# Two attention loops joined into one pipeline of 16 items, and a choice of tokens by counting greater probabilities

## The edit

The causal loop and the last loop become one sequence of steps without hardware loops: the first item of the last loop enters as the new item of the step in which the last causal item is in the middle. The choice is made for one or two sequences at a time. TensorE transposes each expert's column of probabilities, broadcast over 128 columns, so that each partition holds the whole row of 256; VectorE subtracts its own token's probability, compares with a tie table and counts; a token with fewer than 128 greater ones is chosen. The ranks of a sequence are spread over the steps 4 to 14. GpSimd issues six gathers, sums the first sequence, issues two more, sums the second, and issues the rest. The first item of the token loop is woven with the folding of the second matrix. `w2` is loaded early into the tile H, and the sums and splits of `w1` and `w2` into high and low halves move into the token loop, from GpSimd to VectorE in part.

```diff
...
-        GROUP_SEQS = ((0, SEQS - 2), (SEQS - 2, SEQS))
-        flat = lambda c: c[:].rearrange("p a b -> p (a b)")[0:(SEQS - 2) * EXPERTS, 0:TOKENS]
-        tops, chosen = [flat(pos), flat(ln1w)], flat(ln1b)
-        top8 = [sb(f"top8{i}", [(SEQS - 2) * EXPERTS, 8]) for i in range(2)]
-        MS = sb("MS", [P, HALVES, SEQS, EXPERTS])
-        GS = sb("GS", [P, HALVES, SEQS, EXPERTS])
+        ROUTE_GROUPS = ((0, 1), (1, 3), (3, 5), (5, 7), (7, SEQS))
+        UP = 2.0 ** 60
+        tie = ln1w[:].rearrange("p a b -> p (a b)").bitcast(BF16)[:, 0:HALVES * TOKENS].rearrange("p (h t) -> p h t", h=HALVES)
+        spare = [(ln1b, 0), (ln1b, TOKENS), (ln1b, 2 * TOKENS), (ln1w, HALVES * TOKENS)]
+        above = [t[:].rearrange("p a b -> p (a b)").bitcast(BF16)[:, at:at + TOKENS] for t, at in spare]
+        RANK = sb("RANK", [P, HALVES, EXPERTS])
+        own = sb("own", [P, 2, HALVES, EXPERTS + 2])
+        both = sb("both", [P, 2, HALVES, EXPERTS + 2])
+        MG = sb("MG", [P, 2, HALVES, SEQS, EXPERTS])
+        MS, GS = MG[:, 0], MG[:, 1]
...
+        def groups_at(offset, j):
+            return [g for g, (a, b) in enumerate(ROUTE_GROUPS) if b + 1 + offset == j]
+        def ranks_at(j):
+            if 4 <= j <= 9:
+                return [divmod(j - 4, 2)]
+            return [(j - 7, 0), (j - 7, 1)] if 10 <= j <= SEQS + 6 else []
+        def rank_count(n, part):
+            return 2 * n + part + 1
+        def rank_bank(n, part):
+            return 3 if part and n >= 3 else 0
...
-            for t in range(SEQS * HALVES):
+            def gather(t, landed):
                 pool.indirect_dma_start(X[:, t, :], None, d["emb"],
-                                        bass.IndirectOffsetOnAxis(ap=idx[:, t:t + 1], axis=0)).then_inc(rows_first if t < 2 * HALVES else rows_in, 16)
+                                        bass.IndirectOffsetOnAxis(ap=idx[:, t:t + 1], axis=0)).then_inc(landed, 16)
+            def embed(n, s):
+                nc.gpsimd.tensor_tensor(ys[s][:, :, 0:DIM], tiles(X, n), pos[:], ALU.add).then_inc(a_y.sem, 1)
+            for t in range(2 * HALVES):
+                gather(t, rows_first[t // HALVES])
+            for t in range(2 * HALVES, 3 * HALVES):
+                gather(t, rows_in)
             pool.wait_ge(dve_consts, 7)
+            pool.wait_ge(ld_pos, 16)
+            for n in range(2):
+                pool.wait_ge(rows_first[n], 16 * HALVES)
+                embed(n, n)
+                if n == 0:
+                    for t in range(3 * HALVES, 4 * HALVES):
+                        gather(t, rows_in)
+            for t in range(4 * HALVES, SEQS * HALVES):
+                gather(t, rows_in)
...
+            for i in range(SEQS + 2):
+                soon, _, mid, back, last = items(i, 5)
+                if i == 1:
+                    tok_end()
+                if i == 2:
+                    ties()
+                causal_step(soon, mid, back, last, entry=(i - SEQS, i % 2) if i >= SEQS else None)
+            for i in range(2, SEQS + 4):
+                soon, _, mid, _, last = items(i, 5)
+                ffn_step(soon, mid, last, tail=(SEQS - 1, 1) if i == 2 else None, rows=(SEQS - 4 + i, i % 2) if i < 4 else None)
...
+            def tok_first():
+                tok_step((0, 0), None, None, None, None)
+                folded(1, VO, 2, DIM)
...
+            def second_layer():
+                dve.wait_ge(ld_w2, 32)
+                nc.vector.tensor_tensor(w2ab[:, 0], w2ab[:, 0], w2ab[:, 1], ALU.add).then_inc(pre_ffn, 1)
+                for h in range(HALVES):
+                    nc.vector.tensor_tensor(b2[:, h], b2ab[:, 0], b2ab[:, 1], ALU.add).then_inc(pre_ffn, 1)
+            def second_layer_low():
+                dve.wait_ge(weights_hi, 3)
+                nc.vector.scalar_tensor_tensor(w2l[:], w2ab[:, 0, 0:HT], WS, w2h[:], ALU.mult, ALU.subtract).then_inc(pre_ffn, 1)
+            for t in (own, both):
+                nc.vector.memset(t[:], 0.0)
+            def first_layer_low():
+                dve.wait_ge(weights_hi, 7)
+                nc.vector.scalar_tensor_tensor(w1[:, 2], w1_raw[:, 0], WS, w1[:, 0], ALU.mult, ALU.subtract).then_inc(pre_ffn, 1)
+                nc.vector.scalar_tensor_tensor(w1[0:TAIL + 2, 3], w1c_raw[0:TAIL + 2], WS, w3_hi[0:TAIL + 2], ALU.mult, ALU.subtract).then_inc(pre_ffn, 1)
...
+            def rank(n, part):
+                dve.wait_ge(tiles_set, 9 + 1 + HALVES)
+                dve.wait_ge(rows_made, rank_count(n, part))
+                if rank_count(n, part) > 1:
+                    dve.wait_ge(ranked, rank_count(n, part) - 1)
+                for i, e in enumerate((2 * part, 2 * part + 1)):
+                    row = bank(rank_bank(n, part))[:, i * TOKENS:(i + 1) * TOKENS]
+                    for h in range(HALVES):
+                        k = nc.vector.scalar_tensor_tensor(above[i * HALVES + h], row, PR[:, h, n, e:e + 1], tie[:, h], ALU.subtract, ALU.is_gt,
+                                                           accum_out=RANK[:, h, e:e + 1])
+                k.then_inc(ranked, 1)
+                if part:
+                    dve.wait_ge(ranked, rank_count(n, part))
+                    chosen = own[:, 0, :, 0:EXPERTS]
+                    link(nc.vector.tensor_scalar(chosen, RANK[:], CAP - 0.5, None, ALU.is_lt))
+                    link(nc.vector.scalar_tensor_tensor(own[:, 1, :, 0:EXPERTS], PR[:, :, n, :], 1 / UP, chosen, ALU.mult, ALU.mult))
+                    link(nc.vector.tensor_tensor(both[:, :, :, 0:EXPERTS], own[:, :, :, 0:EXPERTS], own[:, :, :, 1:EXPERTS + 1], ALU.add))
+                    nc.vector.tensor_tensor(MG[:, :, :, n, :], both[:, :, :, 0:EXPERTS], both[:, :, :, 2:EXPERTS + 2], ALU.add).then_inc(routed, 1)
+            def ranks(j):
+                for n, part in ranks_at(j):
+                    rank(n, part)
...
+            def causal_step(j, S, chunks, new, mid, back, last):
                 if last:
-                    n, s = last
-                    dve.wait_ge(S["x3"].sem, S["x3"].done(n))
-                    row_stats(lambda h: x3[s][:, h], bsr4[s], rv4[s], EPS_FFN, C_["bn"], C_["ag"], C_["ve"], C_["rs"], n)
-                first_choice(back, SEQS - 1, 2)
+                    ffn_stats(*last)
                 if back:
-                    n, s = back
-                    dve.wait_ge(S["pj"].sem, S["pj"].done(n))
-                    dve.wait_ge(S["base"].sem, S["base"].freed(n))
-                    nc.vector.tensor_tensor(h2[s][:], bank(3)[:, 0:2 * DIM].rearrange("p (a b) -> p a b", a=2), tiles(H, n), ALU.add).then_inc(S["h2"].sem, 1)
+                    add_projection(*back)
+                ranks(j)
                 if new:
                     split_queries(S, *new)
+                for g in groups_at(1, j):
+                    choice_probs(g)
                 if new:
                     split_keys(S, *new)
                 if back:
-                    n, s = back
-                    dve.wait_ge(S["h2"].sem, S["h2"].done(n))
-                    row_stats(lambda h: h2[s][:, h], bsr3[s], rv3[s], EPS_ROW, S["bn3"], S["ag3"], S["ve3"], S["rs3"], n)
-                if mid and isinstance(mid[0], int) and mid[0] == SEQS - 1:
-                    choice_probs(0)
+                    projected_stats(*back)
                 if new:
                     first_heads(S, *new)
-                if new:
-                    maxima(S, CAUSAL1, *new, range(len(CAUSAL1)))
-                first_choice(mid, SEQS - 1, 0)
+                    maxima(S, chunks, *new, range(len(chunks)))
...
+            for j in range(SEQS):
+                new, mid, back, last = items(j, 4)
+                if j == 1:
+                    tok_end()
+                causal_step(j, B_, CAUSAL1, new, mid, back, last)
+            _, mid, back, last = items(SEQS, 4)
+            causal_step(SEQS, C_, FULL, (0, 0), mid, back, last)
...
+            for j in range(1, SEQS + 2):
+                new, mid, back = items(j, 3)
+                ffn_step(j, new, mid, back, tail=(SEQS - 1, 1) if j == 1 else None, rows=(SEQS - 3 + j, (j + 1) % 2) if j < 3 else None)
...
+            def tok_first():
+                tok_front1(0, 0)
+                pe.wait_ge(fold_set, 1)
+                tok_queries(0, 0)
+                pe.wait_ge(ld_fold, 64)
+                fold_weights(2, 2, 0, DIM, (0,))
+                tok_scores(0, 0)
+                fold_weights(2, 2, 0, DIM, (1,))
+                pe.wait_ge(fold_set, 2)
+                tok_values(0, 0)
...
+            def rank_rows(j):
+                for n, part in ranks_at(j + 1):
+                    g = [a <= n < b for a, b in ROUTE_GROUPS].index(True)
+                    pe.wait_ge(probs_made, g + 1)
+                    for i, e in enumerate((2 * part, 2 * part + 1)):
+                        for h in range(HALVES):
+                            k = nc.tensor.transpose(bank(rank_bank(n, part))[:, i * TOKENS + h * P:i * TOKENS + (h + 1) * P],
```

(178 more changed lines are left out.)

465 lines of the change are left out of this document (202 added, 263 removed).

## The computation

```python
def _L0_tok_ref(...):
    y = emb[x] + pos_encoding(...)
    q, k, v = y @ Wq + bq, y @ Wk + bk, y @ Wv + bv
    a = softmax(einsum('bsh,bth->bst', q, k)) @ v @ Wo + bo
    y = layernorm2d(y + a, ln1_w, ln1_b)
    f = gelu((y @ W1 + b1) @ W2 + b2)
    return layernorm2d(y + f, ln2_w, ln2_b)
def _L0_ffn_ref(...):
    probs = softmax(einsum('bnc,ec->bne', x, w_router))
    gate, idx = top_k(swapaxes(probs, 1, 2), cap)          # cap = 128 of 256
    dispatch = one_hot(idx, N)
    combine = dispatch * gate[..., None]
    y = norm(x) * gamma1 + beta1
    xg = einsum('becn,bnd->becd', dispatch, y) * in_mask   # expert e: the first 24, 48, 96, 192 columns
    h = einsum('becn,becf->bnf', dispatch, xg @ w1.T + b1)
    ...                                                    # 12-head full attention beside gelu, then w2
    z = einsum('becn,beco->bno', combine, (yg @ w2.T + b2) * out_mask)
    return x + z[..., :C] + z[..., C:]
h = _L0_tok_ref(x, ...)
h = h + _L0_attn_ref(_layernorm(h), ...)                   # causal, 12 heads of 16
h = h + _L0_ffn_ref(_layernorm(h), ...)
```

## The kernel as it stood

| | |
|---|---|
| median of three runs | 533.88 us |
| profiled execution | 532.78 us (span in the trace 531.0 us) |
| PE (TensorE matmul) busy | 423.6 us, 80% |
| DVE (VectorE) busy | 332.9 us, 63% |
| ACT (ScalarE) busy | 266.4 us, 50% |
| POOL (GpSimd) busy | 223.8 us, 42% |
| chain that ended last, by engine | PE 57%, DVE 16%, issue 9%, ACT 9%, POOL 5%, DMA 2% |

### Its profile

How to read it: one execution, slowest core, us unless ns; L and a number is a source line. 1 busy time by engine, 2 the same in 40 slices (tenths; PEclk the granted TensorE clock), 3 DMA queues, 4 the chain that set the end, 5 groups by cost and what they waited for, 6 DMA issues and landing times.

```text
span 531.0 us, 11193 instructions
## 1 busy us (share of the span) xinstructions
PE 423.6 (80%) x4112; PEld 315.1 (59%) x4120; DVE 332.9 (63%) x743; ACT 266.4 (50%) x404; POOL 223.8 (42%) x345
## 2 busy tenths in 40 slices
PE   0788898886556899999997823497999999999895
PEld 0666786875434556765575513264586775867664
DVE  4003578787665687878878766878875574654601
ACT  0012345554154356645664642174947749477580
POOL 3711134455745255456643563404245153421423
PEclk9979899896678999999999655788999999999988
DMA  4910200000000110110014001101101011010001
GB/s 165 355 38 14 107 0 1 0 1 20 20 1 2 21 22 1 22 20 20 0 21 157 1 2 20 21 1 22 21 1 36 1 36 26 9 35 16 2 16 31
DMA packets 23581, 17.33 MB, mean 33 GB/s; under 512 B 18322, under 2 KB 22516, under 8 KB 22900
## 3 DMA queue, kind: packets, MB, share of 16 engines
q1 hardware_dynamic: 22772, 15.22, 10.5%
q0 software_dynamic: 768, 1.57, 0.9%
HBM read 11.02 MB, written 1.57 MB: 24 GB/s over the span
## 4 chain that ended last, share of the span: by engine, by line
PE 57%; DVE 16%; issue 9%; ACT 9%; POOL 5%; DMA 2%; POOLq 0%; ACTq 0%; DVEq 0%; SPq 0%
PE PS L1122 45%; PE PS L1274 6%; ACT PT L680 4%; DVE QS L960 4%; PE PS L1155 4%; POOL X L439 2%; PE PS L1349 2%; DVE QT L951 2%; DVE QS L925 1%; ACT QS L659 1%; DMA X<-in_emb,idx 1%; DVE ON L974 1%; DVE bs L824 1%; DVE top L1007 1%; POOL PT L490 1%
## 5 line engine op out<-in xcount | busy, mean ns | idle before, releaser
L960 DVE TENSOR_REDUCE QS<-PS 128x4 f16<-128x1024 f32 (+2 forms) x88 | 100.0, 1178 | 42.2 <-PE PS L1122 41.1
L680 ACT ACTIVATE PT<-PS 128x1024 f32<-128x1024 f32 (+1 forms) x88 | 84.3, 995 | 35.3 <-PE PS L1122 35.3
L1122 PE MATMUL PS<-QT 64*128 64x256 f16 (+1 forms) x768 | 63.9, 265 | 13.6 <-ACT PT L680 6.5
L587 POOL TENSOR_TENSOR fold<-H,fold 128x512 f16<-128x512 f32 x24 | 27.2, 1164 | 86.1 <-ACT H L780 86.1
L1122 PEld LDWEIGHTS PS<-QT 64*128 64x128 f16 x768 | 24.6, 95 | 51.1 <-issue 23.3
L1122 PE MATMUL PS<-PT,VA 128*32 128x256 f32 (+1 forms) x768 | 50.4, 372 | 3.5 <-POOL PT L513 2.1
L1274 PE MATMUL PS<-ident,QS 128*128 128x128 f16 x576 | 39.4, 225 | 14.7 <-DVE QS L925 10.6
L1274 PEld LDWEIGHTS PS<-ident,QS 128*128 128x128 f16 x576 | 35.0, 101 | 19.0 <-ACT QS L659 9.8
L447 POOL TENSOR_TENSOR rstd<-rv,half_neg 128x2 f32<-128x2 f32 x24 | 16.8, 701 | 64.8 <-DVE rv L857 64.2
L597 ACT COPY OT<-PS 96x512 f32<-96x512 f32 x16 | 9.3, 581 | 60.6 <-PE PS L1155 60.6
L513 POOL TENSOR_SCALAR_AFFINE_SELECT PT<-PT 128x1536 f32<-128x1536 f32 x16 | 24.8, 1550 | 29.1 <-ACT PT L680 28.6
(11 more groups left out here) (166 smaller groups left out, 924.9 us busy)
## 6 DMA issues: line engine op xcount, KB each, us to landing
fold<-in_fold_l SPq DMA_DIRECT2D x2, 1158.0 KB, 5.6
PT<-in_w SPq DMA_DIRECT2D x1, 2016.0 KB, 7.8
fold<-in_w SPq DMA_DIRECT2D x1, 1536.0 KB, 6.3
out<-h SPq DMA_DIRECT2D x8, 192.0 KB, 2.1
fold<-in_fold_r SPq DMA_DIRECT2D x1, 1152.0 KB
PT<-in_wqkv SPq DMA_DIRECT2D x1, 576.0 KB, 15.2
xT<-XS SPq DMA_TRANSPOSE x32, 2.5
X<-in_emb,idx POOLq DMA_INDIRECT x16, 6.5
```

The source lines that it names most:

```text
L587: nc.gpsimd.tensor_tensor(hidl[s][:, ks], hidf[:, ks], hidh[s][:, ks], ALU.subtract).then_inc(S["hl"].sem, 1)
L680: nc.scalar.activation(dst, pair_view(6 - 2 * (k % 2), nh // 2, w), ACT.Exp, scale=SCALE).then_inc(S["exp"].sem, 1)
L960: nc.vector.tensor_reduce(dst, pair_view(2 * (k % 2), nh // 2, w), AX.X, ALU.max, negate=True).then_inc(S["max"].sem, 1)
L1122: return nc.tensor.matmul(out, l, r, start=start, stop=stop, skip_group_check=free)
```

## Timing with the edit

Run time went down by 0.89%.

The changed kernel takes 530.16 us (median of 20 runs, 525.02 to 534.53) against 534.25 us before; the ratio is 0.9911, 95% interval 0.9881 to 0.994. The forecast was 511 us. The profiled execution of the changed kernel is its fastest: 525.02 us, span 523.2 us. So the differences between the two profiled executions add up to 7.8 us, more than the 4.1 us between the medians. The ratio leaves out the four of the twenty runs that took over 1.5% more than the fastest; the median is of all twenty.

A forecast was written before the change was run, and what follows sets the result against it. The prediction took TensorE to bound the kernel from the eviction of causal item 1 on, with the rhythm broken between the loops. Its sum: 533.9 - 37.5 - 6 + 10.6 + 6 + 4 = 511 us, range 501 to 522.

The forecast's parts named there:

- Joining the loops: Between causal and last loop: 79.9 us between evictions of raw heads becomes 42.3 us, removing about 37.5 us.
- The opening: At the start: sums between the gathers start the first item some 10 us earlier; 6 us counted as gain.
- The 4 us of the weights: In the token loop: weight preparation moves onto VectorE, which is on the chain of waits there; adds 4 us.
- The ranks: In the full steps: 64 transposes add 10.6 us; 64 VectorE passes, 27 us, make TensorE wait 6 us over 11 steps.
- the 6 us for TensorE's waits: Where VectorE, with passes ahead of the split of queries, comes late, TensorE waits: 6 us over 11 steps.
- The transposes: On TensorE in its full steps: 64 transposes of broadcast probabilities, 0.66 us for four, add 10.6 us.
- The strongest rival: Ranks delay the query split in all 16 steps, about 3 us each; with slower unrolled code, about 537 us; slower 0.03.

## Looking back

### Why the prediction was wrong

The direction was right, the size was not: 511 us was forecast, with a range of 501 to 522 us, and 530.16 us was measured, 0.9% below before by the ratio. The main cause is the counting passes on VectorE: without them the changed kernel takes 500.7 us. From the eviction of the first causal item's raw heads to the end, the passes cost 26.7 us, where the forecast had 6 us.

- **Joining the loops: right in mechanism and nearly in size.** Forecast was a gain of 37.5 us between the evictions of the seventh causal item and of the first item of the last loop. Measured were 35.2 us (79.9 to 44.7 us). With neither passes nor transposes the joined kernel takes 502.2 us, beside 533.9 us for the old kernel without its rounds: 31.7 us for joining, opening and weights together, where the forecast adds up to 39.5 us. In the traces of these two, the stretch between the loops is 34.0 us shorter, the opening is not shorter, and items 0 to 7 of the last loop take 2.0 us longer.
- **The opening: the early start came, a gain from it is not shown.** Forecast was 6 us gained at the start and 4 us lost to the weight preparation. TensorE's first transposes came 9.1 us earlier and its third folding 6.2 us earlier (31.34, not 37.56 us). In the profiled execution, the fastest of its kernel, 4.2 us of it were left at the first eviction. The five altered kernels with the new opening reached that eviction between 176.0 and 180.8 us, the two kernels with the old opening at 178.1 and 180.1 us. The 4 us of the weights were not measured by themselves.
- **The ranks: the failed step.** The forecast counted 10.6 us for the transposes on TensorE and 6 us for its waits, since 27 us of passes would take "about what the removed rounds took". The price of the work was right: four passes took 1.62 us, so 64 take 26 us, and the old rounds took 28 us. The step that failed is the 6 us for TensorE's waits. The forecast held the passes against removed rounds of about the same busy time, but taking those out gave nothing back: the old kernel without them was no faster (ratio 1.0057, 1.0011 to 1.0103). The passes stand ahead of the splits that TensorE needs next, and hold a bank that its products need. Behind the first eviction TensorE waited 18.3 us for the splits, 7.6 us without the passes, and 8.7 us for that bank: 19.4 us of waits in place of 6. With what followed from them, the passes cost 26.7 us from the first eviction to the end, of which 7.1 us fall in two causal steps (21.4 us against 17.8 us each without the passes) and 17.7 us in the five steps of the last loop that carry eight passes each (133.7 us against 116.0 us). With half the passes the kernel took 517.4 us, in between.
- **The transposes: overpriced.** Forecast 10.6 us; leaving them out as well brought no measurable gain (502.2 us against 500.7 us), and 0.9 us in each of four of those five steps. In the causal loop four of them took 0.60 us of TensorE without making a step longer (17.36 us with and without them): without them TensorE waited 0.41 us at that place.
- **Not foreseen: two amplifiers.** In two causal steps the 1.6 us of passes cost 3.6 us; in three other causal steps, which have the same four passes, they cost 0.4, 0.4 and 0 us. In the two long ones they pushed small operations on VectorE into GpSimd's masking of 1.55 us, and one of them, over four numbers a partition, took 0.94 us in place of 0.17 us. TensorE then waited 2.99 us, and the next 24 transposes took 2.02 us in place of 1.50 us. With those operations moved behind the copies of the first heads, all passes kept, both steps fell to 18.7 us, TensorE's wait to 1.51 us, and the transposes to 1.50 us. That move took the operations' own 0.7 us away as well, so not all of the 2.7 us is the collision; and a gain in the whole is not shown (527.2 us, ratio 0.9823, 0.9733 to 0.9914). In the last loop the clock fell too: the granted clock was 0.82 in the 29.1 us step, 0.94 in those of 27.0 and 26.7 us, and 1.00 in those of 25.5 us. At full clock a step with eight passes costs 2.7 us more with the passes than without (25.5 and 22.8 us), which is 13.3 us of the 17.7; the rest, 4.4 us, goes with the steps in which the clock fell.
- **The strongest rival** was that the ranks delay each of the 16 steps by about 3 us. It named the right mechanism, with too many steps: only 7 of them were hit hard. Its 537 us does not follow from its terms: 16 times 3 us is 48 us, more than the 43.5 us it gives back, and what the unrolled code would cost was never priced.

The Trainium skill, page "GPSIMD Engine Reference", section "1. Specifications", says that GpSimd's interfaces to SBUF are shared with VectorE, with contention when a VectorE instruction runs in a two-port mode or has two SBUF inputs. The traces agree. Besides the product of 0.94 us, four more VectorE operations were drawn out in the altered kernels: with half the passes (1.34 us), with the operations behind the counts moved too (1.44 us), and in the old kernel without its rounds (1.84 and 2.45 us). Two of the five (1.34 and 1.84 us) have two SBUF inputs, and three (0.94, 1.44 and 2.45 us) read one fp32 tensor from SBUF, a kind that the Trainium skill, page "VectorE: DVE Perf Modes", section "The perf-mode tier table (the rule you actually need)", lists at 2x, by both SBUF read ports for one tensor. All five ended within 0.2 us of a GpSimd operation's end. A reduction of 16 numbers that began in the masking of the 0.94 us case took its usual 0.16 us, and a copy out of the accumulators beside a GpSimd operation its usual 0.21 us.

The Trainium skill, page "TensorE: Matmul & The Clock Gate", section "What's actually happening", says that the array runs at 1.2 or 2.4 GHz by how busy it has lately been. The trace agrees: after a wait of 2.94 us ten products took 1.78 us and not 1.00 us, and after the next wait of 1.40 us 24 transposes took 2.72 us and not 1.50 us. Which wait costs the clock is not settled: after waits of 1.70 and 1.71 us the transposes took 2.72 us, after waits of 1.34 and 1.71 us they took 1.50 us, and with the probabilities moved they took 2.72 us after those same 1.34 and 1.71 us. The same opening, too, ran at different clocks in different executions, which I did not explain further.

### What to carry to other kernels

Removed and added work of equal busy time is not of equal worth: ask of each piece which engine waits behind it in the queue, and take the old one away alone before counting it as a gain. Work that needs no result soon belongs behind the operations that feed the bottleneck engine, and its small companions away from long GpSimd operations. The same four passes cost 0.4 us in one causal step and 3.6 us in the next, so ask at each place how much slack there is and what the delayed work will meet. A wait on TensorE may cost more than its length, since the clock can fall with it. No length was safe or fatal here: it fell in a step with two waits of 1.7 us, and with half the passes one wait of 2.57 us left the clock up (transposes in 1.50 us) and another did not (2.72 us).

### What the runs showed of the hardware that was not expected

- A VectorE operation over 4 or 16 numbers a partition took 0.94 and 1.34 us in place of 0.17 us, and ended with the GpSimd operation that ran beside it; a compare of 256 numbers a partition took 2.45 us. In the kernel before it took 1.24 us and ended 0.14 us behind a GpSimd operation, so it was probably drawn out there too. Over 8 partitions in place of 24, with no GpSimd operation beside it, it took 0.28 us:

```profile
318.78 1.24 DVE L1010 TENSOR_SCALAR ln1b<-pos 24x256 f32<-24x256 f32 x1
...
381.17 0.28 DVE L1010 TENSOR_SCALAR ln1b<-pos 8x256 f32<-8x256 f32 x1
...
317.16 2.72 POOL L559 TENSOR_TENSOR w<-PT,QT 66x1344 f16<-66x1344 f32 x1
```

- The same opening of the kernel reached the first eviction anywhere from 173.9 to 180.8 us. In the stretch from 60 to 80 us it ran at a granted clock of 1.00 in one execution and of 0.91 in another:

```profile
60.00:80.00 20.00, 17.88 (x107) 15.82 (x106) 17.63 (x49) 11.09 (x21) 9.31 (x14) 1.00 0.00 0
```

```profile
60.00:80.00 20.00, 18.92 (x101) 16.15 (x99) 14.31 (x40) 8.03 (x16) 7.49 (x11) 0.91 0.00 0
```

The first is the changed kernel, the second the one without passes and transposes. The changed kernel's own runs spread over 9.5 us (525.02 to 534.53), wider than the 4.9 us of those before (531.16 to 536.02).
